# Dividing attention outputs after packing them: one reciprocal and multiplication per half of the heads

**Profiler page.** The page is one execution under the profiler, slowest core; times in us unless marked ns, Lnnn a source line. Parts: engine busy times, 40 slices in busy tenths (PEclk is TensorE's granted clock), DMA queues, the critical chain, the costliest instruction groups (busy, mean ns, idle before and its releaser), DMA issues. The chain is left out here.

```text
span 1858.4 us, 25370 instructions
## 1 busy us (share of the span) xinstructions
PE 1341.5 (72%) x9073; PEld 699.1 (38%) x9073; DVE 1253.6 (67%) x3124; ACT 679.0 (37%) x820; POOL 526.3 (28%) x388
## 2 busy tenths in 40 slices
PE   2676867777677786778876664545447998999996
PEld 2432611112311113325554443323324556655565
DVE  8567388884788856675537466996997875434443
ACT  0243125666156673244423241331332211334431
POOL 6344025001030003332306452763762700000000
PEclk9765769999789997658996766556557999799998
DMA  5422601000500003311043613003003200000000
GB/s 174 117 59 53 138 10 55 7 7 9 114 4 7 7 7 84 83 34 31 1 91 80 137 31 74 1 9 71 1 10 111 80 1 12 1 1 12 12 13 12
DMA packets 57854, 81.71 MB, mean 44 GB/s; under 512 B 18557, under 2 KB 29058, under 8 KB 57474
## 3 DMA queue, kind: packets, MB, share of 16 engines
q1 hardware_dynamic: 43906, 55.09, 11.6%
q10 hardware_dynamic: 10272, 13.47, 4.1%
q0 software_dynamic: 3552, 11.54, 2.1%
HBM read 52.05 MB, written 17.25 MB: 37 GB/s over the span
## 5 line engine op out<-in xcount | busy, mean ns | idle before, releaser
L1041 ACT ACTIVATE area<-psum 128x1024 f32<-128x1024 f32 (+1 forms) x352 | 346.0, 1028 | 371.8 <-PE psum L707 312.9
L1324 DVE TENSOR_REDUCE mhalves<-psum 128x2 f16<-128x1024 f32 x256 | 307.0, 1224 | 37.9 <-PE psum L653 32.2
L734 PE MATMUL psum<-area,vs 128*32 128x512 f32 (+1 forms) x1408 | 232.2, 740 | 9.9 <-ACT area L1041 5.3
L707 PE MATMUL psum<-qs,ks 49*128 49x512 f16 (+1 forms) x640 | 139.4, 447 | 67.2 <-DVE mhalves L1324 25.5
L1660 POOL TENSOR_SCALAR vare<-mv 128x8 f32<-128x8 f32 x16 | 4.0, 248 | 588.5 <-DVE mv L1277 524.9
L653 PE MATMUL psum<-ks,qs 49*128 49x512 f16 x512 | 108.4, 423 | 74.1 <-ACT area L1041 49.6
L518 PE MATMUL psum<-ht,wm 128*128 128x512 f16 x576 | 133.4, 394 | 14.3 <-ACT area L1065 8.4
L695 PE MATMUL psum<-identf,vs 128*77 128x128 f32 x256 | 63.7, 428 | 99.1 <-POOL vs L1724 99.1
L707 PEld LDWEIGHTS psum<-qs,ks 49*128 49x128 f16 (+1 forms) x640 | 32.0, 104 | 260.6 <-issue 117.2
L1696 POOL MEMSET qs<- 1x4096 uint32 x10 | 35.0, 3504 | 329.0 <-PE psum L707 312.2
L1326 DVE TENSOR_REDUCE m<-psum 128x8 f16<-128x616 f32 (+1 forms) x96 | 88.2, 934 | 47.7 <-PE psum L661 46.9
(11 more groups left out here) (207 smaller groups left out, 2428.9 us busy)
## 6 DMA issues: line engine op xcount, KB each, us to landing
scratch<-area SPq DMA_DIRECT2D x28, 512.0 KB, 5.3
ht<-onorm SPq DMA_DIRECT2D x288, 32.0 KB, 2.0
qs<-scratch SPq DMA_DIRECT2D x60, 128.0 KB, 4.1
qs<-scratch ACTq DMA_DIRECT2D x60, 128.0 KB, 4.4
ks<-scratch SPq DMA_DIRECT2D x24, 128.0 KB, 4.0
ks<-scratch ACTq DMA_DIRECT2D x24, 128.0 KB, 6.7
stage<-in_L_xcond_w_m_dram POOLq DMA_DIRECT2D x12, 256.0 KB, 3.4
stage<-in_L_xcond_e_w_dram POOLq DMA_DIRECT2D x12, 256.0 KB, 3.1
```

The source lines that it names most:

```text
L707: mm = pe.matmul(sl[k][0:nk, j * 512:(j + 1) * 512], ks[lo:lo + HALF, 2 * p + j, at_:at_ + nk], qs[lo:lo + HALF, p, qh * 512:(qh + 1) * 51 ...
L734: mm = pe.matmul(o[32 * c:32 * c + 32, :], vs[0:nk, vt, 2 * p + j, :], e[qh][0:nk, j, :], start=(kt == 0), stop=(kind != "self" or kt == T ...
L1041: act.activation(pr[0:nk, n % RP, :], src[0:nk, :], ACT.Exp, scale=SCALE).then_inc(free(("s", a, b, i)), 1)
L1324: dve.tensor_reduce(mhalves[:, p % 2, n, :, t:t + 1], src, AX.X, ALU.max, negate=True).then_inc(free(("p1", a, b, p, u)), 1)
```

**Old kernel.**

| | us |
|---|---|
| median of 3 runs | 1864.25 |
| profiled execution, its own time | 1860.17 |
| its span in the trace | 1858.4 |
| PE (TensorE matmul) busy | 1341.5 (72%) |
| DVE (VectorE) busy | 1253.6 (67%) |
| ACT (ScalarE) busy | 679.0 (37%) |
| POOL (GpSimd) busy | 526.3 (28%) |
| granted TensorE clock, mean share of full speed | 0.802 |
| VectorE, multiplication of 128x1024 (L1433), each | 1.22 |

**Reference program.**

```python
q = (xq @ Wq + bq).reshape(B, Lq, nh, dh)
...
scores = jnp.einsum('bqhd,bkhd->bhqk', q, k) / jnp.sqrt(jnp.float32(dh))
attn = jax.nn.softmax(scores, axis=-1)
out = jnp.einsum('bhqk,bkhd->bqhd', attn, v).reshape(B, Lq, H)
return x_q + (out @ Wp + bp)
```

**Modification.** ScalarE copies the undivided product of each pair from PSUM into `onorm` (`out_copy`). SyncE copies from there the outputs to `ht` as before, and with as many further copies the rows of sums to a tile with the same layout: for the first eight heads the half `ht[:, 1 - b, 0, :]` of the other sequence, for the last eight `sums` in `area`. VectorE then divides each half of the heads at once (`divide`): one reciprocal of 128x1024 and one multiplication of 128x1024. The first half is divided in the middle of a self-attention call and at the end of VectorE's part of the other calls; the second half in `post`, where TensorE's output projection now waits for it. ScalarE's `turn` waits for the first division, and the MLP that follows a call for the second.

```diff
@@ helpers
+        def sums_of(b, c):
+            return ht[:, 1 - b, 0, :] if c == 0 else sums
+        def update_left(a, b):
+            if b:
+                return (a, b - 1, 1)
+            i = calls.index((a, b))
+            if not i:
+                return None
+            return ("m1", B - 1, 1) if a == "w2" else (*calls[i - 1], 1)
@@ TensorE, post
-                for g in range(2):
-                    pe.wait_ge(sem(f"pack{g}"), at(f"pack{g}", a, b, HP - 2 + g))
+                pe.wait_ge(sem("scaled"), at("scaled", a, b, 1))
@@ ScalarE, turn
+                    if attn_before and c == 0:
+                        act.wait_ge(sem("scaled"), at("scaled", *attn_before[-1], 0))
@@ ScalarE, attn
+                def out_copy(p):
+                    act.wait_ge(sem("pv"), at("pv", a, b, (p + 1) * per - 1))
...
+                    act.activation(onorm[:, (p % 2) * 512:(p % 2) * 512 + 512], sl[2 + 2 * (p % 2)][:, 0:512], ACT.Identity
+                                   ).then_inc(free(("o", a, b, p)), 1)
...
+                    if per == 2 and i >= 4 and i % 2:
+                        out_copy(i // 2 - 2)
+                    elif per > 2 and i >= per and i % per == 3:
+                        out_copy(i // per - 1)
+                for p in (HP - 2, HP - 1) if per == 2 else (HP - 1,):
+                    out_copy(p)
@@ VectorE, attn
-                def normalize(p, part):
...
-                        dve.transpose(onorm[:, (p % 2) * 512:(p % 2) * 512 + 512], tv).then_inc(sem("on"), mark("on", a, b, p))
-                        return
...
-                    dve.transpose(tv, sl[2 + 2 * (p % 2)][:, 0:512]).then_inc(free(("o", a, b, p)), 1)
...
-                    linked(dve.reciprocal(rec[:, 0:16], tq[:, :, D]))
-                    linked(dve.tensor_tensor(tq[:, :, 0:D], tq[:, :, 0:D], rec[:, 0:16].unsqueeze(2).to_broadcast([P, 16, D]), ALU.mult))
...
+                    if per > 2 and p == HP // 2 and i % per == 8:
+                        divide(a, b, 0)
+                if per == 2:
+                    divide(a, b, 0)
+            def divide(a, b, c):
+                for g in range(2):
+                    dve.wait_ge(sem(f"pack{g}"), at(f"pack{g}", a, b, HP // 2 * (c + 1) - 2 + g))
+                linked(dve.reciprocal(sums_of(b, c), sums_of(b, c)))
+                dve.tensor_tensor(ht[:, b, c, :], ht[:, b, c, :], sums_of(b, c), ALU.mult).then_inc(sem("scaled"), mark("scaled", a, b, c))
@@ VectorE, post
             def post(a, b):
+                divide(a, b, 1)
@@ SyncE, pack
-                    sp.wait_ge(sem("on"), at("on", a, b, p))
+                    emptied(sp, ("o", a, b, p))
+                    if p == 0 and update_left(a, b):
+                        filled(sp, ("post", *update_left(a, b)))
+                    total = sums_of(b, p // 4)
...
-                            sp.dma_start(ht[row:row + D, b, h // 8, dst:dst + n], onorm[32 * c:32 * c + D, lo + src:lo + src + n]
-                                         ).then_inc(sem(f"pack{p % 2}"), mark(f"pack{p % 2}", a, b, p, by=16))
+                            for d, to_ in ((0, ht[row:row + D, b, h // 8, dst:dst + n]), (D, total[row:row + D, dst:dst + n])):
+                                sp.dma_start(to_, onorm[32 * c + d:32 * c + d + D, lo + src:lo + src + n]
+                                             ).then_inc(sem(f"pack{p % 2}"), mark(f"pack{p % 2}", a, b, p, by=16))
```

More of the change, by code:

```diff
@@ L266, in build @@
         pr = area[:, 0:RP * L].rearrange("p (r n) -> p r n", r=RP)
-        turned = area[:, 7168:8192]
+        sums = area[:, 7168:8192]
         hid = area[:, :].bitcast(F16).rearrange("p (r s k n) -> p r s k n", r=2, s=2, k=8)
@@ L978, in ln @@
                     tmp = tmp32_of(i, b, c)
+                    attn_before = [s[1:] for s in sched[:sched.index(("turn", i, b))] if s[0] == "attn"]
+                    if attn_before and c == 0:
+                        act.wait_ge(sem("scaled"), at("scaled", *attn_before[-1], 0))
                     if n:
@@ L1022, in top_exp @@
                     act.activation(top_p[n % 4], top_p[n % 4], ACT.Exp, scale=SCALE).then_inc(sem("tope"), mark("tope", a, b, n // 2, n % 2))
+                def out_copy(p):
+                    act.wait_ge(sem("pv"), at("pv", a, b, (p + 1) * per - 1))
+                    gn = group_no[(a, b, p)]
+                    if p == 0 and update_left(a, b):
+                        act.wait_ge(sem("xu"), at("xu", *update_left(a, b)))
+                    if gn > 1:
+                        before = next(k for k, v in group_no.items() if v == gn - 2)
+                        act.wait_ge(sem(f"pack{p % 2}"), at(f"pack{p % 2}", *before))
+                    act.activation(onorm[:, (p % 2) * 512:(p % 2) * 512 + 512], sl[2 + 2 * (p % 2)][:, 0:512], ACT.Identity
+                                   ).then_inc(free(("o", a, b, p)), 1)
+                per = len(steps_of(kind)) // HP
                 if kind == "top":
@@ L1051, in mlp @@
                         dve_done = calls_before_mlp(m)
-                        act.wait_ge(sem("on"), at("on", *dve_done, HP - 1))
+                        act.wait_ge(sem("scaled"), at("scaled", *dve_done, 1))
                     for j in range(4 if m == "m1" else 8):
@@ L1375, in side @@
                             maxima(t[1], t[2]) if t[0] == "p1" else turned_out(t[1])
-                def normalize(p, part):
[L1380 to L1385, removed]
-                        dve.transpose(onorm[:, (p % 2) * 512:(p % 2) * 512 + 512], tv).then_inc(sem("on"), mark("on", a, b, p))
-                        return
-                    dve.wait_ge(sem("pv"), at("pv", a, b, (p + 1) * per - 1))
-                    if gn > 1:
-                        dve.wait_ge(sem("on"), gn - 1)
-                    dve.transpose(tv, sl[2 + 2 * (p % 2)][:, 0:512]).then_inc(free(("o", a, b, p)), 1)
-                    emptied(dve, ("o", a, b, p))
-                    tq = tv.rearrange("p (q d) -> p q d", d=32)
-                    linked(dve.reciprocal(rec[:, 0:16], tq[:, :, D]))
-                    linked(dve.tensor_tensor(tq[:, :, 0:D], tq[:, :, 0:D], rec[:, 0:16].unsqueeze(2).to_broadcast([P, 16, D]), ALU.mult))
                 side(start)
```

**After the run.** Change in run time: +12.5%.

The changed kernel took 2094.9 us (median of 4 runs, 2090.9 to 2100.9) against 1863.1 us before (4 runs, 1861.6 to 1865.3). The ratio is 1.1246, with a 95% interval of 1.1214 to 1.1277: 231.8 us slower. The profiled execution's span is 2094.6 us.

What follows compares the result with a forecast made beforehand. It took three engines to share the load, with SyncE's nearly full issue queue as the larger cost: 50 + 44 + 40 - 35, about +99 us, taken a little lower to 1955 us, range 1880 to 2015.

Steps and rivals of the forecast that it cites:

- A reciprocal of 128x1024 takes 6.6 us: VectorE, two divisions per call: 6.25 ns per further element gives 6.6 us; with a 1.2 us multiplication 7.8, 156 over twenty.
- The copies cost 94 us: SyncE's pack: each copy becomes two at 589 ns an issue; 50 us in cross calls plus 44 in windowed calls.
- forecast 50: Four cross calls: 32 more issues each, 19 us, about 6.5 us of it slack; 12 us per call, 50 in all.
- forecast 44: Two windowed calls: 48 more issues each on SyncE, 28 us, of which 22 per call were left, 44 in all.
- Only the second division of a call is exposed: Between last copy and TensorE's output projection: 4 of 7.8 us exposed in each of ten calls, 40 us in all.
- The first division is paid out of VectorE's relief: VectorE: 186 us removed, 156 us of divisions added, some 30 us relieved; no exposed time counted for the first division.
- VectorE's relief in the self-attention and top-k calls brings 35 us: Four self and top-k calls, VectorE taken as loaded throughout: 9 us gained per call, 35 in all.
- The strongest way to the other side: Doubled issues hide, both divisions fall into VectorE's waits for query loads: 35 us gain, 1829 us; chance of faster 0.13.

**Why the prediction missed.**

It forecast 1955 us (1880 to 2015), slower by 92; the kernel took 2094.9 us, slower by 231.8. The direction was right, and so were the two costs that it named, the copies and the division; the total was too small by a factor of two and a half.

**The main cause** is the division of each half of the heads at once, 140.8 us of the 231.8. Of these, 87.7 are the twenty reciprocals (without the copies of the sums the kernel took 1974.9 us, without the reciprocals too 1887.2). The other 53.1 are the multiplications and the order that they force (those 1887.2 us are 29.6 above the kernel before; without any division it was 23.5 below). Nearly as much, 114.5 us, is the doubled number of copies on SyncE's queue: without them the changed kernel took 1974.9 us, and with as many added to the kernel before the change that one took 115.4 us more. What the change gains, ScalarE's copies in place of VectorE's normalization, is 23.5 us. The sum is 114.5 + 87.7 + 53.1 - 23.5 = 231.8. Taken out in the other order, the reciprocals cost 80.2 us and the copies 122.1, so division and copies stand close together. The prediction had 94 us for the copies, 40 for the division and 35 as the gain: of the 133 us that its sum of 99 lacks, 101 lie in the division.

Point by point:

- *A reciprocal of 128x1024 takes 6.6 us, worked out from 203 ns for 8 and 253 ns for 16 elements.* Right: 6.55 us. From two short instructions of different length the cost per element, 6.25 ns, carried over to 1024. The Trainium skill, "VectorE: DVE Perf Modes", section "First, the fixed hardware budget", says that the reciprocal iterates, with a repeat count of 8; a multiplication of the same size took 1.22 us in this trace, so the reciprocal is dearer here too, 5.4 times, and the rate itself is in the rows.
- *The copies cost 94 us, by 589 ns for an issue and a queue that is nearly full.* The size was nearly right: 114.5 to 122.1 us by the runs. The traces with and without the copies of the sums differ by 121.5 us: the four cross calls with the hand-overs behind them lost 55 of these (forecast 50), the two windowed calls 49 (forecast 44), and the four other calls, counted at nothing, 18. The path was another one. The prediction had the output projection wait for the last copies. In the trace ScalarE's copies into `onorm`, which holds two pairs, wait for the copies out of it (146 us of idle time before them), and the next call's transposition stands behind them; and the row maxima, which go through the same queue, come later. TensorE waited 72.5 us for these in its second pass of scores, 30.7 without the copies of the sums and 42.3 before the change.
- *Only the second division of a call is exposed, by 4 of its 7.8 us, 40 us in all.* This is the step that failed: reciprocals and multiplications with their waits cost 87.7 + 53.1 = 140.8 us. No row stood behind the 4 us. The output projection runs at the hand-over, beside the splits (VectorE's part of the next call's query and key projection), and the change puts splits, division, projection and update in a row: in the first cross call the update came at 164.8 us instead of 137.6. Take as the hand-over the time from the last value matmul of a call to the first score matmul of the next. Without the copies of the sums, leaving out the reciprocals shortens nine of the ten by 6.5 to 8.2 us, the length of one whole reciprocal or more, and leaving out the rest of the division shortens them by another 1.6 to 8.7. That is 111 us over nine hand-overs, 12.4 each where 4 were counted (behind the tenth come no scores; there it is 5.6). So not a part of the second division is exposed but all of it, and the order that it forces besides.
- *The first division is paid out of VectorE's relief.* In the cross, windowed and top-k calls it stayed hidden, as forecast: leaving out both reciprocals of a call saved about one. In the self-attention calls it was exposed. There the division stops VectorE for 7.8 us in the middle of the call, TensorE runs out of work for 7.3 us, and its granted clock drops. The windows of the changed kernel, before, during and after that stop (busy us by engine and instructions, then clock):

```profile
409.00:427.00 18.00, 13.20 (x98) 2.87 (x98) 15.20 (x14) 12.54 (x15) 0.00 (x0) 1.00 0.07 16
427.00:436.00 9.00, 1.92 (x14) 0.37 (x14) 8.97 (x4) 2.00 (x3) 0.00 (x0) 0.79 0.00 0
436.00:459.00 23.00, 19.14 (x105) 3.54 (x109) 16.31 (x16) 12.82 (x14) 0.00 (x0) 0.71 0.04 9
```

  With the copies kept and the reciprocals left out, the last two of these stretches of the call read:

```profile
412.00:421.00 9.00, 6.85 (x49) 1.41 (x49) 8.19 (x10) 5.78 (x6) 0.00 (x0) 1.00 0.01 2
421.00:444.00 23.00, 17.42 (x129) 3.81 (x129) 19.35 (x19) 15.54 (x18) 0.00 (x0) 1.00 0.05 12
```

  The clock goes from full speed to 0.71 in the 23 us after the stop, so for part of them TensorE runs at 1.2 instead of 2.4 GHz; without the reciprocal there is neither the stop nor the drop. The call took 223.9 us, against 213.0 before; without copies of the sums and without reciprocals it took 213.3. By the difference that the reciprocals make in the two self-attention calls, with the copies and without them, a reciprocal of 6.55 us cost 9 to 12 us there.
- *VectorE's relief in the self-attention and top-k calls brings 35 us.* Too much. Without any division, where the relief is whole (68 us in these four calls by the durations of the normalization), they gained 2.5 and 4.9 us (self) and 6.6 and 8.1 (top-k), 22 in all. In the self-attention calls VectorE then waits for TensorE instead: the idle time before the maxima grew from 37.9 to 51.7 us. VectorE was busy for 175 of the 213 us of such a call, and the prediction read that as the limit; the run shows that it alone didn't set the pace.
- *The strongest way to the other side, 1829 us with the divisions and copies hidden.* It did not come; yet ScalarE's copies alone, with nothing divided, took 1839.4 us, so two thirds of the 35 us that it named are there, and what it needs to be had costs more than ten times as much.

What stays open: how the 53.1 us divide between the multiplications (24 us busy) and the order of the waits was not measured apart. Nor is it shown by a run of its own that issues and not transfers cost: with the copies of the sums moved to ScalarE's queue the kernel took 2120.3 us, because the issues, 0.61 us each there, held up its exponentials. That part rests on the traces, in which the queue issues without a gap, copies land in 1.9 to 2.0 us as before, and the DMA engines are busy for 0.22 of the time. No run tried the second division ahead of the splits, or fewer and larger copies.

**What to carry to other kernels.**

Count what a change adds to a queue, not only to engines: an issue of 0.59 us is as real as an instruction, and 352 more on a queue that was nearly full cost 115 us, in the old order and in the new one; what else goes through that queue comes later too. Before gathering many small operations into a large one, count elements: the packed rows hold each sum sixteen times, so the reciprocals went from 1280 elements per partition to 20480 and, at 6.25 ns for each further one, from 20 to 131 us. And work that moves from the middle of a stage, where it overlaps, to the hand-over between two stages is paid at its full length, with the order that it forces: here 12.4 us per hand-over for a division of 7.8.

**What the hardware showed that was not expected.**

Issuing a DMA occupies SyncE and ScalarE alike: 0.59 and 0.61 us for a copy of 32 KB, so moving issues to an engine with other work makes that engine stop. The Trainium skill, "DMA: Bandwidth & Descriptors", section "Issuing engines are not separate DMA queues", says that issuing on several engines saves only the time of the issue, "which is usually small relative to the DMA itself". Here it is 0.59 us beside 1.9 us to landing, and as copies overlap and issues in one queue don't, it is the issue that sets the rate. Size hardly counts: copies of 4 KB in the windowed calls landed in 1.7 us, those of 32 KB in 2.0. One stop of 7.3 us on TensorE in a stretch at full clock took the granted clock to 0.71 in the 23 us that followed; without the stop it stayed at 1.00.
